# Shared experts in plain fp32, and a running sum that is kept in PSUM

**Trace summary.** How to read it: one execution, slowest core, us unless ns; L and a number is a source line. 1 busy time by engine, 2 the same in 40 slices (tenths; PEclk the granted TensorE clock), 3 DMA queues, 4 the chain that set the end, 5 groups by cost and what they waited for, 6 DMA issues and landing times.

```text
span 3093.5 us, 55896 instructions
## 1 busy us (share of the span) xinstructions
PE 2233.7 (72%) x21056; PEld 1721.7 (56%) x21056; DVE 1683.2 (54%) x4681; ACT 974.6 (32%) x1826; POOL 1846.2 (60%) x1716
## 2 busy tenths in 40 slices
PE   6888888888888888888886299999994333333431
PEld 3655656565565655555555288888894233233321
DVE  3555554555545454545454288888864544454444
ACT  2433333333333333333332155555551111011000
POOL 2355555555554555555544566666657777777776
PEclk8988998898988999999997599999997666666665
DMA  4223232322222222222221377777784455445443
GB/s 170 66 71 103 73 103 73 100 71 95 78 86 83 83 83 83 83 83 83 83 71 61 121 274 275 275 278 275 273 298 146 153 163 154 150 153 162 154 129 119
DMA packets 207370, 420.50 MB, mean 136 GB/s; under 512 B 25601, under 2 KB 124929, under 8 KB 207106
## 3 DMA queue, kind: packets, MB, share of 16 engines
q1 hardware_dynamic: 157954, 282.65, 27.2%
q0 software_dynamic: 49152, 134.28, 13.2%
HBM read 215.50 MB, written 201.33 MB: 135 GB/s over the span
## 4 chain that ended last, share of the span: by engine, by line
PE 38%; POOL 20%; DVE 17%; another core or an unknown queue 9%; issue 9%; ACT 6%; DMA 0%; POOLq 0%; DVEq 0%; SPq 0%
POOL gb L1004 19%; PE A L382 5%; PE A L355 4%; PE A L433 4%; PE A L450 4%; PE A L549 4%; PE A L533 4%; ACT pr L593 3%; PE A L472 3%; DVE mx L682 3%; PE A L437 3%; DVE xl L866 3%; PE A L516 3%; PE A L465 2%
## 5 line engine op out<-in xcount | busy, mean ns | idle before, releaser
L967 POOL DMA_INDIRECT xs<-xn,idx x512 | 501.9, 980 | 708.9 <-PE A L450 317.0
L1004 POOL DMA_INDIRECT gb<-ys,idx x512 | 590.4, 1153 | 174.4 <-issue 174.4
L516 PE MATMUL A<-ident,xr 128*128 128x128 f32 x1408 | 209.4, 298 | 477.1 <-DVE xl L866 425.0
L516 PEld LDWEIGHTS A<-ident,xr 128*128 128x128 f32 x1408 | 180.0, 154 | 517.2 <-issue 449.6
L593 ACT ACTIVATE pr<-A 128x512 f32<-128x512 f32 x512 | 264.3, 603 | 563.7 <-remote 308.8
L900 DVE SCALAR_TENSOR_TENSOR ob<-gb,gw,ob 128x256 f32<-128x256 f32 x512 | 205.5, 479 | 419.4 <-DMA gb<-ys,idx 419.4
L682 DVE TENSOR_REDUCE mx<-A 128x4 f32<-128x512 f32 x512 | 316.7, 680 | 184.1 <-remote 124.3
L621 ACT ACTIVATE act<-A 128x512 f32<-128x512 f32 x208 | 124.5, 598 | 603.2 <-remote 334.5
L615 ACT ACTIVATE xh<-A 128x512 fp32r<-128x512 f32 x352 | 194.1, 599 | 296.1 <-PE A L516 162.4
L989 POOL TENSOR_TENSOR hl<-act,hh 128x512 fp32r<-128x512 f32 x144 | 187.2, 1300 | 147.0 <-DVE hh L871 147.0
L413 PE MATMUL A<-km,qt 32*128 32x256 f32 x2048 | 235.4, 428 | 21.5 <-issue 18.8
(11 more groups left out here) (158 smaller groups left out, 4615.8 us busy)
## 6 DMA issues: line engine op xcount, KB each, us to landing
xr<-xs SPq DMA_DIRECT2D x144, 512.0 KB
ys<-yo SPq DMA_DIRECT2D x144, 512.0 KB, 3.8
xb<-in_x SPq DMA_DIRECT2D x32, 512.0 KB
cg<-in_ctx_t SPq DMA_DIRECT2D x32, 512.0 KB
yd<-xb SPq DMA_DIRECT2D x32, 512.0 KB, 3.1
x2d<-xn SPq DMA_DIRECT2D x32, 512.0 KB, 3.3
xr<-x2d SPq DMA_DIRECT2D x32, 512.0 KB
yr<-yd SPq DMA_DIRECT2D x32, 512.0 KB
```

What stands on the lines that cost most here:

```text
L516: ins = tr(banks[c][:, q * P:(q + 1) * P], xr[t % 3][:, q, c * P:(c + 1) * P], ident[:, :])
L967: q.indirect_dma_start(xs, bass.IndirectOffsetOnAxis(ap=idx[:, n, k:k + 1], axis=0), x2[g % 4][:, i, :], None).then_inc(sent[g % 4], 16)
L1004: q.indirect_dma_start(gb[p][:, i, k, :], None, ys, bass.IndirectOffsetOnAxis(ap=idx[:, n, k:k + 1], axis=0)).then_inc(got[p], 16)
```

**Timings so far.**

| | before |
|---|---|
| median of 3 runs | 3096.91 us (3094.17 to 3101.55) |
| profiled execution, its own time | 3095.29 us |
| span of the profile | 3093.5 us |
| TensorE busy (share of the span) | 2233.7 us (72%) |
| weight loads busy | 1721.7 us (56%) |
| VectorE busy | 1683.2 us (54%) |
| ScalarE busy | 974.6 us (32%) |
| GpSimd busy | 1846.2 us (60%) |
| chain that ended last | TensorE 38%, GpSimd 20%, VectorE 17% |

**Computes.**

```python
x = x + _L0_xattn_ref(_layernorm(x), ctx_1024, ctx_1024, Wq, Wk, Wv, Wo)
x = x + _L0_ffn_ref(_layernorm(x), ...)

def _L0_ffn_ref(x, shared_up, shared_down, routed_up, routed_down, router_w):
    xt = x.reshape(-1, h)
    up_s = jnp.einsum('th,seh->tse', xt, shared_up)
    shared = jnp.einsum('tse,she->th', gelu(up_s), shared_down)
    probs = softmax(xt @ router_w.T)
    topk_p, topk_i = jax.lax.top_k(probs, 4)
    gate = zeros_like(probs).at[arange[:, None], topk_i].add(topk_p)
    up_r = jnp.einsum('th,reh->tre', xt, routed_up)
    act = gelu(up_r) * gate[:, :, None]
    routed = jnp.einsum('tre,rhe->th', act, routed_down)
    return (shared + routed).reshape(b, s, h)
```

**Modification.** The weights of the two shared experts are loaded once, at the start, as fp32 (`wsh`), and are not split any more; `wall` holds the 16 routed experts alone. In the last stage ScalarE copies the transposed tokens to `xf` in fp32, the up product takes 2 passes of fp32 in place of 6 of fp32r, the gelu's output goes into the down product as it is, and that takes 2 passes for each quarter of a group in place of 6. SUM adds `yr` into the PSUM banks of the down product, and the weighted sums of the gathered rows read and write these banks; the last of the four writes to `ob` in SBUF, which shares its memory with `yo`. The banks come free at the end of SUM, before that at its beginning.

```diff
-        wall = sb("wall", [P, NX, 2, 2, E], F32R)
+        wall = sb("wall", [P, NRT, 2, 2, E], F32R)
+        wsh = sb("wsh", [P, NSH, 2, E])
+        xf = [sc(f"xf{k}", [P, KC, T]) for k in range(2)]
-        ob = [sc(f"ob{k}", [P, GT, E]) for k in range(2)]
+        ob = yo
...
+            sp.dma_start(wsh[:, :, :, :], wall_in[:, 0:NSH, :, :]).then_inc(w_in, 16)
...
-            pe.wait_ge(w_in, 80)
+            pe.wait_ge(w_in, 96)
...  (TensorE, U: shared experts)
+                    w = wsh[:, (r - NT) % NSH, 0, :]
+                    passes = [(w[:, c * P:(c + 1) * P], xf[t % 2][:, c, :]) for c in range(KC)]
...  (TensorE, DN: shared experts)
+                        passes = [(act[:, r % 4, tok], wsh[:, k, 1, :]) for k, r in enumerate(ups)]
...  (ScalarE, TR)
+                    if t < NT:
+                        ac(xh[t % 2][:, c, :], banks[c][:, :], ACT.Copy).then_inc(x_hi, 1)
+                    else:
+                        ac(xf[t % 2][:, c, :], banks[c][:, :], ACT.Copy).then_inc(drain[c], 1)
...  (VectorE, U)
-                if r >= NT:
-                    dve.wait_ge(h_hi, r + 1)
-                    v.tensor_tensor(hl[:, r % 4, :], act[:, r % 4, :], hh[:, r % 4, :].bitcast(F32), ALU.subtract)\
-                        .then_inc(hs_lo, 1)
...  (VectorE, SUM)
-                    v.tensor_tensor(ob[p][:, 2 * k:2 * k + 2, :].rearrange("p q e -> p (q e)"), banks[b][:, :],
-                                    yr[p][:, 2 * k:2 * k + 2, :].rearrange("p q e -> p (q e)"), ALU.add).then_inc(drain[b], 1)
+                    v.tensor_tensor(banks[b][:, :], banks[b][:, :], yr[p][:, 2 * k:2 * k + 2, :].rearrange("p q e -> p (q e)"),
+                                    ALU.add).then_inc(add_done, 1)
...
                 for k in range(TOPK):
                     for i in range(GT):
-                        ins = v.scalar_tensor_tensor(ob[p][:, i, :], gb[p][:, i, k, :], gw[:, g * GT + i, k:k + 1],
-                                                     ob[p][:, i, :], ALU.mult, ALU.add).then_inc(add_done, 1)
+                        before = i // 2 if k == 0 else 2 + (k - 1) * GT + i
+                        dve.wait_ge(add_done, 16 * g + before + 1)
+                        out_ = part(i) if k < TOPK - 1 else ob[p][:, i, :]
+                        ins = v.scalar_tensor_tensor(out_, gb[p][:, i, k, :], gw[:, g * GT + i, k:k + 1], part(i),
+                                                     ALU.mult, ALU.add)
+                        if k == TOPK - 1 and i % 2 == 1:
+                            ins.then_inc(drain[own[i // 2]], 1)
+                        else:
+                            ins.then_inc(add_done, 1)
```

More of the change, by code:

```diff
@@ L216, in program @@
         wc, x_hi, idx_set = sem("wc"), sem("x_hi"), sem("idx_set")
-        gelu, h_hi, h_lo, hs_lo = sem("gelu"), sem("h_hi"), sem("h_lo"), sem("hs_lo")
+        gelu, h_hi, h_lo = sem("gelu"), sem("h_hi"), sem("h_lo")
         kept = [sem(f"kept{k}") for k in range(2)]
@@ L236, in wait_free @@
             wait(eng, drain[b], NTH[b, stg, n] - 1)
[L238 to L242, removed]
         def run(steps, parts):
@@ L283, in WS @@
             def WS(g):
-                if g + 2 < NX:
+                if g + 2 < NRT:
                     sp.wait_ge(stage_done, g + 1)
@@ L288, in load_weights @@
             def load_weights(r):
-                sp.dma_start(stage[r % 2][:, :, :, :], wall_in[:, r:r + 1, :, :]).then_inc(stage_in[r % 2], 16)
+                sp.dma_start(stage[r % 2][:, :, :, :], wall_in[:, NSH + r:NSH + r + 1, :, :]).then_inc(stage_in[r % 2], 16)
             load_x(0)
@@ L339, in SUM @@
             def SUM(g):
-                sp.wait_ge(add_done, TOPK * GT * (g + 1))
+                sp.wait_ge(add_done, 16 * (g + 1))
+                for b in FFN_BANKS["DN"](NT + g):
+                    wait_drained(sp, b, "DN", NT + g)
                 sp.dma_start(token_rows(out, g), ob[g % 2][:, :, :]).then_inc(stored[g % 2], 16)
@@ L521, in U @@
                 b = 2 + r % 2
[L522 to L526, removed]
                 for c in range(KC):
@@ L529, in U @@
                 wait_free(pe, b, "U", r)
-                passes = [(w[:, 0, kw, c * P:(c + 1) * P], m[t % 2][:, c, :])
-                          for c in range(KC) for kw, m in ((0, xh), (0, xl), (1, xh))]
+                if r < NT:
+                    pe.wait_ge(wc, t + 1)
+                    w = wt[t % 3]
+                    passes = [(w[:, 0, kw, c * P:(c + 1) * P], m[t % 2][:, c, :])
+                              for c in range(KC) for kw, m in ((0, xh), (0, xl), (1, xh))]
+                else:
+                    w = wsh[:, (r - NT) % NSH, 0, :]
+                    passes = [(w[:, c * P:(c + 1) * P], xf[t % 2][:, c, :]) for c in range(KC)]
                 for k, (wgt, m) in enumerate(passes):
@@ L537, in DN @@
                 ups = [t] if t < NT else [NT + NSH * (t - NT) + k for k in range(NSH)]
-                wait_low(pe, ups[-1])
+                if t < NT:
+                    pe.wait_ge(h_lo, t + 1)
+                else:
+                    for r in ups:
+                        wait_drained(pe, 2 + r % 2, "U", r)
                 own = FFN_BANKS["DN"](t)
@@ L543, in DN @@
                     dst = banks[own[q // 2]][:, (q % 2) * E:(q % 2 + 1) * E]
[L544 to L547, removed]
+                    tok = slice(q * P, (q + 1) * P)
+                    if t < NT:
+                        w = wt[t % 3][:, 1, :, :]
+                        passes = [(h[:, t % 4, tok], w[:, kw, :]) for h, kw in ((hh, 0), (hl, 0), (hh, 1))]
+                    else:
+                        passes = [(act[:, r % 4, tok], wsh[:, k, 1, :]) for k, r in enumerate(ups)]
                     for k, (h, w) in enumerate(passes):
@@ L614, in TR @@
                     wait_filled(act_e, c, "TR", t)
-                    ac(xh[t % 2][:, c, :], banks[c][:, :], ACT.Copy).then_inc(x_hi, 1)
+                    if t < NT:
+                        ac(xh[t % 2][:, c, :], banks[c][:, :], ACT.Copy).then_inc(x_hi, 1)
+                    else:
+                        ac(xf[t % 2][:, c, :], banks[c][:, :], ACT.Copy).then_inc(drain[c], 1)
             def U(r):
@@ L619, in U @@
                 if r >= 4:
-                    wait_low(act_e, r - 4)
+                    act_e.wait_ge(h_lo, min(r - 3, NT))
                 ac(act[:, r % 4, :], banks[2 + r % 2][:, :], ACT.Gelu).then_inc(drain[2 + r % 2], 1)
@@ L776, in WS @@
             def WS(g):
-                if g < NX:
+                if g < NRT:
                     s = stage[g % 2][:, :, :, :]
@@ L830, in _ @@
             link(v.tensor_tensor(hop_end[:, :, :], past[:, :, :], per_expert(dend[:, :]), ALU.mult))
-            v.tensor_scalar(tab[:, 2:4], e_of[:, :], float(NSH), None, ALU.add)
+            v.tensor_copy(tab[:, 2:4], e_of[:, :])
             v.reduce_sum(o_of[:, :], hop[:, :, :], AX.X)
@@ L863, in TR @@
             def TR(t):
-                for c in range(KC):
+                for c in range(KC if t < NT else 0):
                     dve.wait_ge(x_hi, KC * t + c + 1)
@@ L869, in U @@
             def U(r):
-                wait_drained(dve, 2 + r % 2, "U", r)
-                v.tensor_copy(hh[:, r % 4, :], act[:, r % 4, :]).then_inc(h_hi, 1)
-                if r >= NT:
-                    dve.wait_ge(h_hi, r + 1)
-                    v.tensor_tensor(hl[:, r % 4, :], act[:, r % 4, :], hh[:, r % 4, :].bitcast(F32), ALU.subtract)\
-                        .then_inc(hs_lo, 1)
+                if r < NT:
+                    wait_drained(dve, 2 + r % 2, "U", r)
+                    v.tensor_copy(hh[:, r % 4, :], act[:, r % 4, :]).then_inc(h_hi, 1)
             def DN(t):
@@ L888, in SUM, with part @@
                 wait(dve, stored[p], 16 * (g // 2))
-                for k, b in enumerate(FFN_BANKS["DN"](NT + g)):
+                own = FFN_BANKS["DN"](NT + g)
+                def part(i):
+                    return banks[own[i // 2]][:, (i % 2) * E:(i % 2 + 1) * E]
+                for k, b in enumerate(own):
                     wait_filled(dve, b, "DN", NT + g)
-                    v.tensor_tensor(ob[p][:, 2 * k:2 * k + 2, :].rearrange("p q e -> p (q e)"), banks[b][:, :],
-                                    yr[p][:, 2 * k:2 * k + 2, :].rearrange("p q e -> p (q e)"), ALU.add).then_inc(drain[b], 1)
-                for b in FFN_BANKS["DN"](NT + g):
-                    wait_drained(dve, b, "DN", NT + g)
-                dve.wait_ge(got[p], 16 * GT * TOPK * (g // 2 + 1))
+                    v.tensor_tensor(banks[b][:, :], banks[b][:, :], yr[p][:, 2 * k:2 * k + 2, :].rearrange("p q e -> p (q e)"),
+                                    ALU.add).then_inc(add_done, 1)
                 for k in range(TOPK):
+                    dve.wait_ge(got[p], 16 * GT * TOPK * (g // 2 + 1))
                     for i in range(GT):
-                        if k > 0:
-                            dve.wait_ge(add_done, (TOPK * g + k - 1) * GT + i + 1)
```

(13 more changed lines are left out.)

**After the run.** The edit cost 0.68% of the run time.

The changed kernel takes 3118.33 us (median of 10 runs, 3111.63 to 3125.71) against 3097.87 us of the kernel before (10 runs): a ratio of 1.0068, 95% interval 1.0055 to 1.0082. The forecast was 3001 us. The profiled execution took 3109.14 us, with a span of 3107.4 us; it was quicker than all ten timed ones.

A forecast was written before the change was run, and what follows sets the result against it. GpSimd's gathers were taken to set the length of the last stage. From 3097 us, 99 us of gather excess was taken off and 3 us of costs added: 3001 us, range 2985 to 3035.

The forecast's parts named there:

- the gathers would stop stalling: Last stage: with one SBUF tensor per weighted sum, GpSimd's excess of about 3.1 us in each of 32 groups goes, 99 us.
- a group would then take 16 x 1.26 = 20.2 us: Last stage: TensorE's new work, 17 us per group even doubled for the lower clock, fits into the gathers' 20.2 us.
- VectorE's removed casts and TensorE's plain fp32 products lie off the path: Last stage: VectorE's removed casts and subtractions cost no path time; TensorE's new work, 17 us, fits into each group.
- The costs of 3 us: On the path: about 2 us awaiting shared weights at the start, about 1 us for the last group's sum from PSUM.
- The way to the other side: Last stage: the three-operand instruction keeps GpSimd out wherever its addend lies, 1 us more per group, 3130 us; slower 0.05.

**Why the prediction was wrong.**

**Main cause.** The changed kernel is 0.68% slower because the move of the running sum to PSUM took away stalls that the kernel needed. Without them GpSimd issues its gathers in an unbroken series, TensorE's results then reach the other engines about 11 us apart, the sums come late, and GpSimd waits 110.5 us for them: more than the 100.1 us that the quicker gathers gave. In the two traces this makes a span 13.9 us longer; the medians differ by 20.5 us. With the plain fp32 products kept and the running sum put back into SBUF alone, the stalls return, GpSimd waits for no sum, and the kernel takes 3082.40 us. The move alone, with the old split products, makes the kernel 1.69% slower (3151.09 us). With a useless stall of about 3 us per group put back and the sum left in PSUM, the changed kernel takes 3091.81 us, and the waits are down to 15.5 us.

**That the gathers would stop stalling** held. The step was that they stall only beside instructions of VectorE that read two SBUF tensors. The 512 gathers take 490.3 us after the change, and the prediction had 491. The Trainium skill's page "SBUF — State Buffer", section "SBUF: two separate sides", describes an exclusive lock of a port pair that VectorE and GpSimd share: a VectorE instruction with two SBUF inputs takes part in it only against a GpSimd instruction that reads SBUF. The traces agree: a gather, which reads its row numbers `idx` from SBUF, took 3.59 us in place of 0.96 us beside the sum that read SBUF twice, and at most 1.02 us after the change.

**That a group would then take 16 x 1.26 = 20.2 us** was the step that failed. It set TensorE's busy time (17 us at most, by the estimate) against the length of a group, and took for granted that TensorE runs at the same pace whatever GpSimd does. Undisturbed it needs even less than the estimate: 3.60, 1.04 and 3.62 us for the up products, the transposes and the down product of a group. In an unbroken series of gathers one matmul of a down product came every 2.8 us, and results reached ScalarE late: up products that had ended by the records at 2536.33 us were read from 2570.72 us on. The same page of the Trainium skill says that TensorE never waits for another engine at SBUF's ports. The runs show that TensorE does slow down while GpSimd issues; by which path, at a port or elsewhere, is not shown. It is not the lower clock alone: at a granted clock of 0.50 four matmuls of an up product took 3.75 us among the gathers, and at 0.58, with no gather running, a whole down product took 6.62 us. That it is not the bytes was measured: with a quarter of them the kernel takes 3117.39 us, with all of them 3118.33 us. That it is not the fetching of instructions is what the trace suggests: in the slow stretch from 2570 to 2601 us of the kernel after, the view of the DMA queues (packets, MB, share of 16 engines) lists these two alone, the gathers and the loads and stores. Over the whole run it lists two queues for instructions as well, with 169 and 91 packets. A fetch that was held back would not be listed either, so this is a sign and no proof.

```profile
q0 software_dynamic: 1177, 3.19, 34.9%
q1 hardware_dynamic: 1056, 1.05, 10.4%
```

The sign stood in the trace of the kernel before. Its timeline has the last up product of a group, and the two gelus for that pair of products:

```profile
2603.72 0.39 PE L533 MATMUL A<-xh,wall 128*128 128x512 f32 x1
...
2607.50 0.60 ACT L621 ACTIVATE act<-A 128x512 f32<-128x512 f32 x1 [9.55 <-remote]
...
2615.33 0.60 ACT L621 ACTIVATE act<-A 128x512 f32<-128x512 f32 x1 [7.23 <-remote]
```

ScalarE is free, the products end at 2604.11 us by the records, and the second gelu starts 11.2 us later, inside the stalled gather (2612.71 to 2616.30 us). The prediction read GpSimd's stall and TensorE's low busy share, and never asked how long a result takes from TensorE to the engine that reads it.

**That VectorE's removed casts and TensorE's plain fp32 products lie off the path** was wrong too, in the kernel's favour. With the sum left in SBUF they make the kernel faster, 3082.40 us against 3097.49 us (0.56%); with the sum in PSUM, 3118.33 us against 3151.09 us. With them VectorE has no casts and subtractions right behind the sum, and the gathers stall less (577.0 us against 590.4 us); TensorE also has 32 matmuls per group in place of 44 to get done in the time it has. Which share each of the two has was not tried.

**The costs of 3 us** that the prediction set for the start (2 us) and the last sum (1 us) did not show: the first gather starts 2.1 us earlier, and the time from the last gather to the end is 12.8 us against 12.7 us.

**The way to the other side** that was named, a stall that stays whatever the operand, is not the one that came. The stall went, and its going was the trouble.

**What stays open** is how issued gathers slow TensorE, and why a pause of 1.8 us on GpSimd helps less than a stall of 3 us: ahead of each group it left 70.7 us of waits (3114.15 us in all), moved to the point where TensorE's next work becomes free 52.3 us (3101.52 us). Both the slowing and the recovery lag: TensorE kept its pace for 15 us after the gathers had resumed at 2521.24 us, and took up a down product only at 2609.22 us, 7.5 us after the last gather ended. That looks like something that fills up and drains, but no run shows what. Every timed run came with a recording of the core (a span and a granted clock), so it is open too whether the recording has a part in the delay.

**What to carry to other kernels.**

A stall of the engine that sets the pace can be what lets the others keep up; before it is taken away, look in the trace for results that reach an idle consumer late, not only at busy shares. When a change has two parts, time each alone: here the plain products alone were worth 15 us and the move of the sum alone cost 53 us, and together they looked like one small loss of 20 us. If a busy share is low, check the pace of single instructions in the stretch where the new limit would lie.

**What the runs showed of the hardware that was not expected.**

- While GpSimd issued indirect gathers of 128 rows every 1.26 us without a break, TensorE fell from 16 matmuls in 3.62 us to one in 2.8 us, and its results reached ScalarE one about every 11 us. After the gathers had resumed at 2521.24 us, TensorE still ran at full pace for 15 us (47 matmuls between 2521 and 2531 us, the up products that end at 2536.33 us).
- In the slow stretch the weight loads and matmuls of a down product start in steps of 0.70 us: from 2499.44 to 2512.74 us in the kernel after each starts about 0.70 or 1.40 us behind the one before, as here:

```profile
2500.84 0.29 PEld L555 LDWEIGHTS A<-wsh,act 128*128 128x128 f32 x1 [2.51 <-issue]
...
2501.54 0.58 PE L555 MATMUL A<-wsh,act 128*128 128x256 f32 x1 [1.52 <-issue]
...
2502.25 0.29 PEld L555 LDWEIGHTS A<-wsh,act 128*128 128x128 f32 x1 [1.13 <-issue]
```

- A quarter of the bytes per row changed nothing (3117.39 us against 3118.33 us).
- A stall of a gather under way, 3.96 us in place of 0.96 us, was enough for ScalarE to get a result that it waited for (its gelu starts 1.29 us into the stall).
- The granted clock of TensorE was 0.50 of full speed in the slow stretch (2500 to 2510 us), its lower level of 1.2 GHz, and 1.00 (2.4 GHz) in the quick one (2521 to 2531 us).
